# Last 48 hidden rows of the expert down product without padding, two token tiles on two row halves of TensorE, and the wait for the fill of the expert buffer at another place

## What was changed

- `h1` of tiles 0 and 2 stays on rows 0 to 47, that of tile 1 goes to rows 64 to 111; `w_e2` is loaded twice, on both row ranges. The second matmuls contract over 48 rows, and the two memsets and their semaphore are gone.
- VectorE writes `h1` with two instructions, one for the even tiles and one for tile 1.
- `yps` places tiles 0 and 2 in one bank and tile 1 in the other; the matmuls come in the order first(0), first(1), rest(0), rest(1).
- GpSimd waits for `init_done` ahead of the scatter of block 0, not ahead of its step 0.

```diff
--- before.py
+++ after.py
@@ -210,7 +210,7 @@
         sC = old[0:F1, at + CAP:at + 2 * CAP]
         h0 = [kvT_all[:, q * CAP:(q + 1) * CAP] for q in range(2)]
         qT_flat = qT[:, :, :].rearrange("p a b -> p (a b)")
-        h1 = [qT_flat[:, q * CAP:(q + 1) * CAP] for q in range(2)]
+        h1 = [qT_flat[:, q * 2 * P:(q + 1) * 2 * P] for q in range(2)]
         yo_all = nc.alloc_sbuf_tensor_at("yo_all", [P, 4, TILES, D], F32, offset=sbuf_at["kv2"])
         yo = [yo_all[:, q, :, :] for q in range(4)]
         both = nc.alloc_sbuf_tensor_at("both", [P, B, 2, D], F32, offset=sbuf_at["xnT_all"])
@@ -233,7 +233,7 @@
         count_ps = [M[:, k * P:(k + 1) * P] for k in range(3)]
         xt_ps = [M[:, 0:CAP], RB[:, 0:CAP]]
         gps, ups, cps = SC[0][:, 0:CAP], SC[0][:, 512:512 + CAP], SC[1][:, 0:CAP]
-        yps = lambda j: A[:, j * D:(j + 1) * D]
+        yps = lambda j: A[:, (0, 2 * D, D)[j]:(0, 2 * D, D)[j] + D]
 
 
         ld = {n: sem("ld_" + n) for n in ("const", "ctx", "x0", "x1", "x2", "x3", "heads0", "heads1", "kr", "q0", "q1", "kv", "o", "gate", "sh")}
@@ -262,7 +262,6 @@
         sgu_done, silu_ready, hs_ready, sd_done, shout_ready = (sem(n) for n in ("sgu_done", "silu_ready", "hs_ready", "sd_done", "shout_ready"))
         we_loaded, x_loaded = ([sem(f"{n}{q}") for q in range(4)] for n in ("we_loaded", "x_loaded"))
         picked_ready, chosen_ready, home_of_slot_ready = (sem(n) for n in ("picked_ready", "chosen_ready", "home_of_slot_ready"))
-        padding_ready = sem("padding_ready")
         xt_done, xt_ready, gu_done, sg_ready, h_ready, dn_done, yo_ready = (
             sem(n) for n in ("xt_done", "xt_ready", "gu_done", "sg_ready", "h_ready", "dn_done", "yo_ready"))
         g_done = sem("g_done")
@@ -344,7 +343,8 @@
                 q = e % 4
                 wait(sp, dn_done, e - 3)
                 sp.dma_start(w_e[q], ew[e, :, :]).then_inc(we_loaded[q], 16)
-                sp.dma_start(w_e2[q][0:F1, :], ew2[e, :, :]).then_inc(we_loaded[q], 16)
+                for r in range(2):
+                    sp.dma_start(w_e2[q][r * U1:r * U1 + F1, :], ew2[e, :, :]).then_inc(we_loaded[q], 16)
 
             for q in range(NX):
                 sp.wait_ge(scattered[q], 16 * TOPK * B // NX)
@@ -352,7 +352,6 @@
             for e in range(4):
                 load_x(e)
             sp.wait_ge(sgu_done, 3 * N // SG)
-            sp.wait_ge(padding_ready, 2)
             for e in range(3):
                 load_weights(e)
             for c in range(E):
@@ -448,6 +447,8 @@
                 pool.tensor_tensor(low, x2T[:, b % 2, :, :], high.bitcast(F32), ALU.subtract).then_inc(x2low_ready, 1)
 
             def scatter(b, choices=range(TOPK)):
+                if b == 0:
+                    pool.wait_ge(init_done, 64)
                 if 0 in choices:
                     pool.wait_ge(home_ready, b + 1)
                     pool.wait_ge(w6_ready, b + 1)
@@ -481,7 +482,6 @@
             pool.wait_ge(split_step, 6)
 
             pool.wait_ge(wo_done, HP)
-            pool.wait_ge(init_done, 64)
             for c in range(B):
                 step(c)
@@ -639,10 +639,10 @@
             for e in range(E + 1):
                 if e < E:
                     act.wait_ge(g_done, e + 1)
-                    wait(act, h_ready, 2 * e - 1)
+                    wait(act, h_ready, 3 * e - 2)
                     act.activation(sG, gps, ACT.Silu).then_inc(sg_ready, 1)
                     act.wait_ge(gu_done, e + 1)
-                    wait(act, h_ready, 2 * e)
+                    wait(act, h_ready, 3 * e)
                     act.activation(sC, cps[0:F1, :], ACT.Silu).then_inc(sg_ready, 1)
                 if e >= 1:
                     leave(e - 1)
@@ -918,7 +918,7 @@
             def gate_up(e, third):
 
                 w = w_e[e % 4][:, 0:DCH * GUW].rearrange("p (c f) -> p c f", c=DCH)
-                pe.wait_ge(we_loaded[e % 4], 32 * (e // 4 + 1))
+                pe.wait_ge(we_loaded[e % 4], 48 * (e // 4 + 1))
                 pe.wait_ge(xt_ready, 2 * e + 2)
 
                 def part(ps, a, b, lo, hi):
@@ -929,9 +929,9 @@
                 def parts(lo, hi):
                     wait(pe, sg_ready, 2 * e - 1)
                     g = part(gps, 0, P, lo, hi)
-                    wait(pe, h_ready, 2 * e - 1)
+                    wait(pe, h_ready, 3 * e - 2)
                     part(ups, P, 2 * P, lo, hi)
-                    wait(pe, h_ready, 2 * e)
+                    wait(pe, h_ready, 3 * e)
                     return g, part(cps[0:GUW - 2 * P, :], 2 * P, GUW, lo, hi)
 
                 with pe.If(third):
@@ -941,19 +941,27 @@
                 last.then_inc(gu_done, 1)
 
             def down(e, third):
-                def tile(j):
-                    q = e % 2
+
+                q = e % 2
+
+                def first(j):
                     pe.matmul(yps(j), h0[q][:, j * P:(j + 1) * P], w_e[e % 4][:, DCH * GUW:EW], start=True, stop=False)
-                    return pe.matmul(yps(j), h1[q][:, j * P:(j + 1) * P], w_e2[e % 4], start=False, stop=True)
+
+                def rest(j, at):
+                    half = slice((j % 2) * U1, (j % 2) * U1 + F1)
+                    return pe.matmul(yps(j), h1[q][half, at:at + P], w_e2[e % 4][half, :], start=False, stop=True)
 
                 with pe.If(third):
-                    pe.wait_ge(h_ready, 2 * e + 2)
+                    pe.wait_ge(h_ready, 3 * e + 3)
                     wait(pe, yo_ready, e)
-                    tile(2)
-                pe.wait_ge(h_ready, 2 * e + 2)
+                    first(2)
+                    rest(2, P)
+                pe.wait_ge(h_ready, 3 * e + 3)
                 wait(pe, yo_ready, e)
-                tile(0)
-                tile(1).then_inc(dn_done, 1)
+                first(0)
+                first(1)
+                rest(0, 0)
+                rest(1, 0).then_inc(dn_done, 1)
 
             rows = load_values(pe, counts, 0, AHEAD)
             turn_rows(0, rows[0] > 2 * P)
@@ -1215,16 +1223,12 @@
             dve.wait_ge(counted, 2)
             dve.tensor_scalar(y_count[:, :], count_ps[2][0:1, 0:E + 2], 16.0, None, ALU.mult).then_inc(counts_ready, 1)
             shared_rows(1)
-            wait(dve, sc_done, 2 * B)
-            dve.memset(qT_flat[:, 0:2 * CAP], 0.0).then_inc(padding_ready, 1)
-            dve.memset(t2_flat[:, 0:4 * D], 0.0).then_inc(padding_ready, 1)
             shared_hidden(3)
             shared_rows(2)
             rows_leave(0)
             for e in range(2):
                 select(e)
             shared_rows(3)
-            dve.wait_ge(padding_ready, 2)
 
             for e in range(E):
                 q = e % 2
@@ -1236,7 +1240,9 @@
                 dve.wait_ge(gu_done, e + 1)
                 dve.tensor_tensor(h0[q], sG, ups, ALU.mult).then_inc(h_ready, 1)
                 dve.wait_ge(sg_ready, 2 * e + 2)
-                dve.tensor_tensor(h1[q][0:F1, :], sC, cps[U1:U1 + F1, :], ALU.mult).then_inc(h_ready, 1)
+                even, odd = ([a.rearrange("p (j n) -> p j n", n=P)[:, t::2, :] for a in (sC, cps[U1:U1 + F1, :])] for t in range(2))
+                dve.tensor_tensor(h1[q][0:F1, :].rearrange("p (j n) -> p j n", n=P), *even, ALU.mult).then_inc(h_ready, 1)
+                dve.tensor_tensor(h1[q][U1:U1 + F1, 0:P].rearrange("p (j n) -> p j n", n=P), *odd, ALU.mult).then_inc(h_ready, 1)
                 if e + 2 < E:
                     select(e + 2)
```

## The program it belongs to

```python
x = x + tanh(g_xattn) * attention(layernorm(x), ctx)
h = layernorm(x)                                   # 2048 tokens x 256
scores = softmax(h @ gate_w.T)                     # 64 experts
topk_w, topk_idx = top_k(scores, 6)                # weights then normalised
buf[e, pos] = h[token]                             # up to C = 384 rows an expert
g = einsum("ecd,efd->ecf", buf, w_gate)            # f: 176 = 128 + 48
u = einsum("ecd,efd->ecf", buf, w_up)
eo = einsum("ecf,edf->ecd", silu(g) * u, w_down)   # contraction over 176
y[token] += eo[e, pos] * weight
x = x + tanh(g_ffn) * (y + shared_swiglu(h))
```

## Where the time went without the edit

| What | Value |
|---|---|
| time, median of 3 | 752.77 us (752.59 to 752.78) |
| the profiled execution | 747.99 us, span 746.2 us |
| busy, PE / PEld / DVE / ACT / POOL | 663.9 / 560.4 / 450.6 / 338.5 / 389.6 us |
| PE in 450 to 700 us of the span | 100% busy, granted clock 1.00 |
| PE in 100 to 110 us of the span | 0% busy, granted clock 0.50 |
| chain that ended last | PE 71%, SPq 9%, DMA 8%, DVE 5% |
| fill of xbuf | 4 transfers of 6576 KB, 49.0 us to landing |
| L501, POOL's indirect adds | x131, 1547 ns each, 6.0 us to landing |
| L946 and L947, the down matmuls (128 and 48 rows) | x274 each, 81.6 us busy each |
| L1237 and L1239, VectorE's products | 554 ns for 128x384; 0.56 us for 48x384 |

### Its profile

The page is one execution under the profiler, slowest core; times in us unless marked ns, Lnnn a source line. Parts: engine busy times, 40 slices in busy tenths (PEclk is TensorE's granted clock), DMA queues, the critical chain, the costliest instruction groups (busy, mean ns, idle before and its releaser), DMA issues.

```text
span 746.2 us, 12536 instructions
## 1 busy us (share of the span) xinstructions
PE 663.9 (89%) x4028; PEld 560.4 (75%) x4028; DVE 450.6 (60%) x1156; ACT 338.5 (45%) x1021; POOL 389.6 (52%) x371
## 2 busy tenths in 40 slices
PE   3997807999999999989989999999999999999930
PEld 1576607888878888867878888888888888888830
DVE  0834704898899899987545555445455545545406
ACT  1145405677667776754214344334444434434320
POOL 3653003245766576667403565656666666565650
PEclk9998968999999999999999999999999999999975
DMA  9999996001111111222455999999999999999759
GB/s 266 420 356 355 353 368 230 1 33 61 46 62 69 54 46 61 77 71 97 137 180 148 238 251 250 238 221 254 225 256 266 267 248 247 244 210 261 167 68 326
DMA packets 89784, 144.19 MB, mean 193 GB/s; under 512 B 8080, under 2 KB 63728, under 8 KB 89328
## 3 DMA queue, kind: packets, MB, share of 16 engines
q1 hardware_dynamic: 62352, 108.58, 44.9%
q0 software_dynamic: 23472, 30.65, 22.0%
q10 hardware_dynamic: 3888, 4.04, 1.6%
HBM read 78.58 MB, written 64.65 MB: 192 GB/s over the span
## 4 chain that ended last, share of the span: by engine, by line
PE 71%; SPq 9%; DMA 8%; DVE 5%; issue 3%; ACT 3%; POOL 2%; POOLq 0%; ACTq 0%
PE SC L926 24%; PE A L947 8%; PE A L946 8%; DMA xbuf<-empty 7%; PE A L732 6%; SPq L332 6%; PE SC L746 6%; PE bank L779 5%; PE bank L847 4%; PE A L767 4%; PE SC L869 3%; PE A L884 2%; DVE qT_low L1021 2%; ACT qT_high L555 2%; POOL xbuf L456 1%
## 5 line engine op out<-in xcount | busy, mean ns | idle before, releaser
L501 POOL DMA_INDIRECT y<-yo_all,home x131 | 202.7, 1547 | 156.5 <-ACT yo_all L636 75.6
L926 PE MATMUL SC<-xnT_all,w_o 128*128 128x256 f32 (+3 forms) x876 | 190.2, 369 | 0.0
L926 PEld LDWEIGHTS SC<-xnT_all,w_o 128*128 128x128 f32 (+1 forms) x876 | 150.9, 187 | 19.7 <-issue 0.3
L636 ACT ACTIVATE yo_all<-A,chosen 128x256 f32<-128x256 f32 x192 | 76.9, 471 | 88.3 <-PE A L947 88.3
L456 POOL DMA_INDIRECT xbuf<-xrow,slot_row x96 | 96.0, 1000 | 27.4 <-issue 26.8
L1237 DVE TENSOR_TENSOR kvT_all<-xnT_all,SC 128x384 f32<-128x384 f32 x64 | 35.5, 554 | 120.7 <-PE SC L926 120.7
L565 ACT ACTIVATE probs<-SC,negmax 128x128 f32<-128x128 f32 x256 | 89.7, 398 | 10.6 <-DVE negmax L1034 10.5
L1175 DVE COPY xnT_all<-bank 128x384 f32<-128x384 f32 x128 | 65.4, 553 | 30.7 <-PE bank L847 30.7
L946 PE MATMUL A<-w_o,kvT_all 128*128 128x256 f32 x274 | 81.6, 379 | 1.4 <-ACT yo_all L636 1.4
L947 PE MATMUL A<-t,qT 128*128 128x256 f32 x274 | 81.6, 379 | 0.0
L646 ACT ACTIVATE xnT_all<-SC 48x384 f32<-48x384 f32 x64 | 30.9, 483 | 79.9 <-PE SC L926 79.9
(11 more groups left out here) (159 smaller groups left out, 1150.5 us busy)
## 6 DMA issues: line engine op xcount, KB each, us to landing
w_o<-ew SPq DMA_DIRECT2D x64, 496.0 KB, 4.0
xbuf<-empty SPq DMA_DIRECT2D x4, 6576.0 KB, 49.0
fused<-xbuf SPq DMA_DIRECT2D x64, 411.0 KB, 5.9
y<-zrow SPq DMA_DIRECT2D x2, 2432.0 KB, 29.6
t<-ew SPq DMA_DIRECT2D x64, 48.0 KB, 4.7
y<-yo_all,home POOLq DMA_INDIRECT x131, 6.0
x_all<-x SPq DMA_DIRECT2D x4, 512.0 KB, 13.6
w_q<-wq SPq DMA_DIRECT2D x2, 1024.0 KB, 16.9
```

The lines of the kernel that those rows point to most:

```text
L501: pool.indirect_dma_start(y2[e % 2], bass.IndirectOffsetOnAxis(ap=home[:, e % NS, j:j + 1], axis=0), yo[e % 4][:, j, :], None, compute_op= ...
L636: ins = act.activation(yo[e % 4][:, j, :], yps(j), ACT.Copy, scale=chosen[:, e % NS, 0, j:j + 1])
L926: mm = pe.matmul(ps[:, lo:hi], w[:, d, a:b], XT[e % 2][:, d, lo:hi], start=(d == 0), stop=(d == DCH - 1))
```

## Timing with the edit

Change in run time: -4.0%.

The changed kernel takes 722.23 us against 752.68 us, medians of four runs each; the ratio is 0.9595 (95% interval 0.9564 to 0.9627). The forecast was 710 us, range 702 to 729. The profiled execution took 721.59 us, span 719.8 us; that of before took 747.99 us, which is 4.7 us under its timed median. That difference will matter.

What follows compares the result with a forecast made beforehand. TensorE was taken to bound the expert stage and GpSimd, by its wait for the fill, the attention stage. The terms summed as 752.8 - 22 - 22 = 709, stated as 710 us, range 702 to 729.

Steps and rivals of the forecast that it cites:

- The stall goes, and no new one comes: Attention stage: fill lands near 113 us, first scatter near 140, so the moved wait waits for nothing; some 0.8 us may stay.
- The slow restart: Attention stage: TensorE restarts at the lower clock after the stall, first twelve score matmuls 2.56 against 1.41 us, about 2 us.
- The passes overlap: Expert stage, last rows of two tiles: matmuls on row halves overlap mostly, saving 0.35 of 0.43 us an expert.
- The second term: Expert stage, down product: overlap of two tiles' 48-row matmuls saves 0.35 us times 64 experts, 22 us; third tiles gain nothing.
- The sentence on the slower side: Expert stage: row halves make TensorE drain at each switch, 0.4 us four times an expert, about 831 us; slower 0.03.
- Off the path: VectorE's extra product (about 0.3 us), 48 KB more weights an expert and the removed memsets do not affect the time.
- The feared bound by GpSimd's scatters: Expert stage: scatters of 3.7 us an expert leave little room under a 4.4 us period, may take back a few microseconds.
- The first term: Attention stage: moving GpSimd's wait for the fill to the first scatter removes TensorE's 20.6 us stall, gain about 22 us.
- the case without overlap: Expert stage: if the 48-row matmuls on row halves do not overlap at all, the kernel takes 731 us.

## Review

### Why the prediction was right in its direction and range, and wrong in how the gain is made up

**The main cause.** Nearly the whole gain is the moved wait. GpSimd used to wait ahead of its first attention step until the transfers that fill the expert buffer had landed, near 113 to 117 us; the root of the second layer norm is behind that wait on the same engine, and TensorE stood still for it, 20.6 us in the profile of before. With the wait alone moved to the first scatter, the kernel took 721.64 us against 752.17, 30.5 us less. With everything but that move it took 750.56 us.

**The stall goes, and no new one comes: right.** The forecast said that the fill lands near 113 us, the first scatter comes near 140, and so it waits for nothing. In the trace after the change it issues at 137.2 us, and ahead of the transposes that had stalled only the weight loads wait, at most 0.8 us.

**The size of that term: too small.** It was put at 22 us: 20.6 less 0.8, plus about 2 for the lower clock. Measured alone it is 30.5. The stall was read from one execution that took 747.99 us, while the timed median beside it said 752.77. With the down product changed and the wait left in place, an execution at its kernel's median (750.63 us) shows GpSimd let go at 117.0 instead of 112.9 us and TensorE still for 25.8 instead of 20.6. The stall ends with a transfer, and that transfer landed at another time in each of the two traces. The slow restart was seen rightly: from the transposes to the second group of scores, 115.64 to 120.53 us (4.9) before, 93.53 to 96.77 (3.2) after, 1.65 us.

The trace of before and that of the kernel with only the wait moved are 27.0 us apart, and they say where the rest lies. The stall is 20.6 us of it and the restart 1.65; the 3.5 us more between the timed medians fit the longer stall of a usual run. Another 3.0 us arose before the stall (the attention matmul ahead of it starts at 93.97 instead of 91.00 us; the granted clock in 60 to 80 us is 0.83 instead of 1.00), and 1.7 us at the first expert (4.54 instead of 2.86 us, by the clock again). Whether these two come from the wait is not shown. With the wait moved the first was there again in the kernel whose 48-row matmuls are kept apart (granted clock 0.83 in the same 20 us), and the second in the changed kernel.

**The passes overlap: right, and even in full.** The forecast took 0.35 of 0.43 us an expert, from a pair of matmuls on column halves. On row halves the four passes take 0.63 us; with both tiles on the same rows they take 1.06 and the kernel 748.71 us instead of 722.23, 26.5 us more, where 64 times 0.43 is 27.5.

**The second term's 22 us: wrong, it is about 1.6 us.** The step that failed is that overlap was the only thing that changes TensorE's time. Each change between matmuls over 128 rows and over 48 costs 0.15 to 0.20 us, and the change brings two an expert: 0.35 us against 0.43 gained, so the period falls from 4.76 to 4.67 us. An expert with a third tile pays four changes and has one overlap, and it gets about 0.3 us longer. 55 x 0.09 less 9 x 0.3 is about 2 us; the expert stage got 1.6 shorter, and the change of the down product alone gave 1.6. On top of the moved wait the timed medians show nothing of it (722.23 with it, 721.64 without); but in the traces the expert stage, counted from behind its first twelve gate and up matmuls, is 319.3 us long with it and 320.9 without, whether or not the wait is moved. The changed kernel's profiled execution lost as much again by a lower clock in those twelve matmuls. With the 48-row matmuls kept apart, four changes instead of two, the kernel took 774.26 us. The Trainium skill, TensorEngine Tiling (Array Packing), section Tiling Modes under Key Properties, says that changing the tiling mode drains TensorE, and that different tiles can work in parallel. The traces agree on the parallel work, with four passes in 0.43 us beside the change, and the 0.15 to 0.20 us that each change costs fit a drain, though no view shows the drain itself.

**The sentence on the slower side named this mechanism: wrong in its price here, and wrong that no row hints at it.** It asked for 0.4 us four times an expert; in the expert stage a change costs half of that or less, and there are two. But rows of before had it. In the setup stage matmuls over 128 rows (L668) and over 64 rows (L669) take turns, at a granted clock of 1.00:

```profile
12.25 0.29 PEld L669 LDWEIGHTS bank<-w_q,w_qr 64*64 64x64 f32 x2 [0.33 <-issue]
12.86 0.29 PEld L668 LDWEIGHTS bank<-w_q,w_qr 128*64 128x64 f32 x2 [0.33 <-issue]
```

Each has the same 0.33 us of idle time, put down to "issue", that the changed kernel shows ahead of its 48-row matmuls. From one such pair of passes, of 128 columns each, to the next it is 0.62 us there, and 0.22 where the row count stays (L911 at 362.80 us to L912 at 363.02): 0.40 us a change. So the price looked higher where less work lay between two changes. The column halves that the forecast took its overlap from (L687) show such idle times too, ahead of their weight load and ahead of that of the full transposes behind them (L694):

```profile
46.28 0.20 PEld L694 LDWEIGHTS A<-cst,aT 128*128 128x128 f32 x2 [0.39 <-issue]
...
47.95 0.20 PEld L687 LDWEIGHTS SC<-w_q,t 128*64 128x64 f32 x4 [0.17 <-issue]
```

**Off the path: right for VectorE's extra product, the second load of the weights and the memsets.** TensorE is 100% busy from 400 to 650 us after the change as well. The feared bound by GpSimd's scatters was never tested, since the period hardly fell.

**How the total came out.** The first term was 8 to 9 us too small and the second 20 us too large, so the sum of 709 was 13 us low. That it was not further off is luck, as one error hid part of the other. The range held 722.23 only because it reached up towards the case without overlap (731).

### What to carry to other kernels

A wait on an in-order engine holds everything behind it, so it belongs directly ahead of the first instruction that needs it; look for one large idle time with a transfer as its releaser before looking at a loop. Price a stall that ends with a transfer from the timed median, not from one trace, above all when the two differ. When a part of a matmul chain goes to half of the rows, count the changes between full and half rows as well as the passes: one overlapped pair saved 0.43 us and the two changes around it cost 0.35. By these figures several pairs in a row would gain more; no run here tried it.

### What the runs showed of the hardware that was not expected

- Two 48-row float32 matmuls of 256 columns on rows 0 to 47 and 64 to 111, into two banks, run side by side with nothing lost: four passes in 0.43 us beside the price of the change (0.63 in all), against 0.86 (1.06 in all) on the same rows.
- A change between matmuls over 128 and over 48 rows costs 0.20 us ahead of matmuls of 256 columns and 0.15 us ahead of the four passes of the transposes. In the setup stage of before, a change between 128 and 64 rows costs 0.40 us where only two passes of 128 columns lie between two changes. It appears as an idle time of 0.33 us of the weight loads, put down to "issue", and not as idle time of TensorE's matmuls, whose busy share stays at 100%.
- Not every change of row count costs this. In the shared expert, matmuls over 96 rows stand between matmuls over 128 rows, and all follow at 0.12 us (trace after the change):

```profile
360.66 0.28 PE L884 MATMUL A<-w_sd_high,hidden_low 128*128 128x256 f32 x1
360.78 0.28 PE L884 MATMUL A<-w_sd_high,hidden_high 96*128 96x256 f32 x1
...
361.02 0.28 PE L884 MATMUL A<-w_sd_high,hidden_low 96*128 96x256 f32 x1
361.14 0.28 PE L884 MATMUL A<-w_sd_high,hidden_high 128*128 128x256 f32 x1
```

- The same fill transfers, 6576 KB each, landed after 49.0 us (median) in the profile of before and after 50.3 to 52.8 in the five others. In the two traces with the stall it was 49.0 and 51.4, and the last of them let GpSimd go at 112.9 and 117.0 us.
